# Issuing the softmax-difference step of a row block one half loop pass earlier in a differential-attention kernel

### Which function is being tuned?

```python
Q, K, V = proj(Wq), proj(Wk), proj(Wv)         # 8 heads, 2 x 128 wide
A1 = einsum('bhqd,bhkd->bhqk', Q1, K1) * scaling
A2 = einsum('bhqd,bhkd->bhqk', Q2, K2) * scaling
attn = softmax(A1, axis=-1) - lam * softmax(A2, axis=-1)
O = einsum('bhqk,bhkd->bhqd', attn, V)
O = O / sqrt(mean(O * O, axis=-1) + EPS) * rms_scale * (1 - LAMBDA_INIT)
attn_out = einsum('bne,de->bnd', O, Wo)
x = layernorm(x + attn_out)
x = layernorm(x + moe_ffn(x))                  # 16 experts, top 2, and a shared one
```

### Which lines change?

In every pass of the loop, the call of `emit_S_dve` moves from the middle of the next pass to the end of the unit's own pass. In the order of VectorE, the row factors and c1 of unit u now come behind the epilogue of unit u-2 in pass u, where they came behind the third copy of transposes in pass u+1. The instructions themselves, their buffers and their sizes stay.

```diff
@@ -624,8 +624,6 @@
             emit_S_span(u, 1)
         if prv:
             emit_TR(u - 2, 1, 2)
-        if 1 <= u <= NU:
-            emit_S_dve(u - 1)
         if cur:
             emit_S_span(u, 2)
         if prv:
@@ -636,6 +634,8 @@
         if prv:
             emit_PV(u - 2, 1)
             emit_epilogue(u - 2)
+        if cur:
+            emit_S_dve(u)
```

### Where does the old version spend its time?

How to read it: one execution, slowest core, us unless ns; L and a number is a source line. 1 busy time by engine, 2 the same in 40 slices (tenths; PEclk the granted TensorE clock), 3 DMA queues, 4 the chain that set the end, 5 groups by cost and what they waited for, 6 DMA issues and landing times.

```text
span 10347.1 us, 122942 instructions; the slowest of 8 cores (10325.1 to 10347.1 us)
## 1 busy us (share of the span) xinstructions
PE 7334.2 (71%) x39429; PEld 3742.1 (36%) x39429; DVE 4916.6 (48%) x7133; ACT 3204.9 (31%) x6026; POOL 2143.9 (21%) x480
## 2 busy tenths in 40 slices
PE   5887666666666666666665455997599769976996
PEld 2333444444444444444443222333233223322332
DVE  0001666666666666666665222444344434443444
ACT  1223555555555555555553220011110101010011
POOL 0001444444444444444443000000000000000000
PEclk9998777777777777777777777998799879987998
DMA  4212000000000000000001234332333233323331
GB/s 102 74 63 80 5 12 21 4 29 4 29 4 29 4 13 21 4 29 4 13 4 37 97 103 89 71 65 57 72 71 62 57 79 64 65 53 82 62 73 37
DMA packets 159430, 477.86 MB, mean 46 GB/s; under 512 B 8098, under 2 KB 81988, under 8 KB 122964
## 3 DMA queue, kind: packets, MB, share of 16 engines
q0 software_dynamic: 31424, 251.80, 12.8%
q1 hardware_dynamic: 127380, 218.20, 6.1%
HBM read 612.71 MB, written 109.05 MB: 70 GB/s over the span
## 4 chain that ended last, share of the span: by engine, by line
PE 56%; DVE 22%; issue 7%; DMA 7%; ACT 6%; DVEq 1%; another core or an unknown queue 1%; ACTq 0%; SPq 0%; POOL 0%; POOLq 0%
DVE AFr L529 12%; PE S1p L920 9%; PE S1p L933 9%; PE ovp L509 9%; PE trp L475 5%; PE S2p L959 5%; PE S2p L435 5%; PE S1p L286 4%; DVE AB L962 3%; ACT AB L451 3%; PE S1p L435 3%; PE S1p L689 2%; DMA AB<-OT 1%; DVE AFr L525 1%; PE S2p L326 1%
## 5 line engine op out<-in xcount | busy, mean ns | idle before, releaser
L558 POOL TENSOR_TENSOR AB<-AB 128x4096 bf16<-128x4096 bf16 x256 | 2027.3, 7919 | 3228.4 <-DVE AB L557 2518.0
L475 PE MATMUL trp<-AB 128*128 128x128 bf16 x8192 | 880.9, 283 | 1088.0 <-POOL AB L558 1084.8
L475 PEld LDWEIGHTS trp<-AB 128*128 128x128 bf16 x8192 | 783.2, 133 | 1355.0 <-issue 1319.0
L529 DVE TENSOR_TENSOR AFr<-AFr 128x256 f32<-128x256 f32 x256 | 1245.8, 4867 | 27.5 <-DVE AFr L525 0.9
L451 ACT ACTIVATE AB<-S1p 128x1024 bf16<-128x1024 f32 x1024 | 1047.9, 1023 | 647.3 <-PE S1p L435 579.0
L923 ACT ACTIVATE AB<-S1p 128x512 bf16<-128x512 f32 x512 | 305.7, 597 | 2917.6 <-PE S1p L920 2607.0
L435 PE MATMUL S1p<-AB 128*128 128x512 bf16 x2048 | 795.4, 479 | 527.3 <-ACT AB L451 438.8
L451 ACT ACTIVATE AB<-S2p 128x1024 bf16<-128x1024 f32 x1024 | 1047.6, 1023 | 95.2 <-ACT AB L451 1.5
L959 PE MATMUL S2p<-AB 128*128 128x512 bf16 x4096 | 976.4, 378 | 133.5 <-DVE AB L939 65.0
L484 DVE COPY AB<-trp 128x1024 bf16<-128x1024 bf16 x1024 | 708.4, 692 | 747.5 <-PE trp L475 655.6
L920 PE MATMUL S1p<-AB 128*128 128x512 bf16 x4096 | 1014.0, 392 | 38.1 <-DMA AB<-gw 38.1
(11 more groups left out here) (131 smaller groups left out, 5202.3 us busy)
## 6 DMA issues: line engine op xcount, KB each, us to landing
AB<-gw POOLq DMA_DIRECT2D x64, 1024.0 KB, 8.3
AB<-uw POOLq DMA_DIRECT2D x64, 1024.0 KB, 12.7
AB<-dw POOLq DMA_DIRECT2D x64, 1024.0 KB, 17.1
QTh<-AB SPq DMA_DIRECT2D x16, 1024.0 KB, 3.9
KTh<-AB SPq DMA_DIRECT2D x16, 1024.0 KB, 3.9
VH<-AB SPq DMA_DIRECT2D x32, 512.0 KB, 2.6
AB<-QTh SPq DMA_DIRECT2D x8, 2048.0 KB, 8.3
AB<-KTh SPq DMA_DIRECT2D x8, 2048.0 KB, 13.4
```

The costliest lines, as they stand in the source:

```text
L475: lambda e, kt=kt, dst=dst, sl=sl: e.transpose(dst[:, 128 * (kt % 8):128 * (kt % 8) + 128], ab(bE1[sl] + 128 * kt, 128), ab(bIDENT, 128)),
L529: sqm = p.add("vector", lambda e, fo=fo: e.tensor_tensor(af(fSQ, 256), af(fo, 256), af(fo, 256), ALU.mult), tag=f"squ{u}")
L558: c2 = p.add("gpsimd", lambda e, sl=sl, s3=u % 3: e.tensor_tensor(ab(bE1[s3], 4096), ab(bE1[s3], 4096), ab(bE2[sl], 4096), ALU.add), waits ...
```

### How long did it take before?

| | us |
|---|---|
| median of 2 timed runs (10913.86 to 10928.29) | 10921.08 |
| the profiled execution's own time | 10348.88 |
| its span, slowest core | 10347.1 |
| attention stage: units one after another, L529 first to last start | 983.2 to 5641.8 |

### What was predicted before the run?

A ring of waits, no full engine, bounds a unit; afterwards c2 7.92, epilogue 2.52 and row factors 2.56 make 13.0 us, plus 0.5 for copies: 13.5, 4.7 less in 256 units, about 1200 off 10921: 9720 us, range 9300 to 9980.

### What happened to the run time?

| | before | after |
|---|---|---|
| median of all timed runs, us | 10910.45 (10 runs) | 9925.57 (11 runs) |
| lowest timed run, us | 10347.74 | 9407.77 |
| ratio after to before, undisturbed runs | | 0.91, 95% interval 0.9055 to 0.9145 |
| span of core 7 in the profiled execution, us | 10347.1 | 9398.3 |
| one unit on core 7, us | 18.27 | 14.57 |

The kernel became faster by 9%. The two medians hold executions in which some cores were granted a lower TensorE clock late in the kernel; the ratio leaves those out. The lengths of a unit come from the attention stage, as first to last start of the epilogue's square (L529) over 255: before (5641.8 - 983.2) / 255, after (4699.1 - 983.7) / 255. In both kernels they differ by less than 0.1 us between cores. On core 7 the 255 units explain 4658.6 - 3715.4 = 943 us of the 949 us by which the span fell.

The account below looks back on a forecast made before the run.

Parts of the forecast that it names:

- waits tied to the GpSimd add c2: In a unit of 18.2 us, from one c2 to the next, a ring of waits bounds it and no engine is full.
- TensorE's 5.10 us of idle time until c2 ended: Transposes of the next pass need c2, so TensorE idles 5.10 us; the change was to end that wait.
- could still be held: In VectorE's epilogue, the square, stretched to 5.61 us, can still wait for c2, with the next c1 behind that epilogue.
- the ring that remains: VectorE's order after the change: c2 7.92, epilogue's end 2.52, row factors to c2 2.56, together 13.0 us a unit.
- copies that wait behind c1: On VectorE, copies of transposes now behind c1 hold up a transpose group; 0.5 us allowed, giving 13.5 us a unit.
- The rival: Transpose copies beside c2 are held by GpSimd like the square: 23.8 us a unit, near 12350 us; chance of slower 0.03.
- a falling TensorE clock: TensorE's clock may fall in the remaining gaps, making the gain less; no size given.

### Why was the prediction right, and where its sum was off?

**Direction: right; mechanism: right in part.** The prediction said that waits tied to the GpSimd add c2, and no full engine, bound a unit of attention, that no work is removed, and that starting c2 one half pass earlier takes a wait for it away. Measured: the ratio is 0.91, interval 0.9055 to 0.9145, and a unit fell from 18.27 to 14.57 us. What it had wrong is which of these waits set the pace, and what binds when they are gone.

**The main cause: c2 no longer runs beside the epilogue's square, nor stands ahead of its reader.** Before, VectorE's square of 128 x 256, with two SBUF inputs, came 2.5 to 4.2 us behind the start of c2 and took 4.87 us on average, until c2 was over; Ln, Exp and the next exponentials on ScalarE stood behind it. After, it takes 0.43 us, at most 0.46 in 256 on the slowest core. In the kernel before with the square alone freed (one factor read from PSUM) a unit takes 16.05 us, 2.2 less. With the reader of c2 alone moved a pass later it takes 18.25, no less. With both it takes 14.59, the unit of the change, though there a later VectorE step, the epilogue's last scaling, was still held beside c2 and took 2.4 us instead of 0.35. So the held square set the pace, and the waits for c2 lay 2.2 us behind it and were worth another 1.5 us only once the square was free. Two waits for c2 are left when the square alone is free, the transposes that read its output and the exponentials that need its input buffer back. The chain of waits of that kernel goes from c2 (48% of it) through the transposes and not through the exponentials; no run takes only one of the two away.

**The Trainium skill bears on this.** Its page "SBUF — State Buffer", section "Who interferes with whom", says that a VectorE instruction with two SBUF inputs contends with a GpSimd instruction that reads SBUF, and fully blocks if it comes second, while one with at most one SBUF input outside the two-port modes does not. The traces agree: 4.87 us beside c2 against 0.43 without it, and 0.48 us beside c2 for the PSUM-reading step just ahead.

**First step that failed: which wait it was.** The prediction led with TensorE's 5.10 us of idle time until c2 ended and named the end of that wait as what the change brings; the square, it said, could still be held. With TensorE's wait alone gone, a unit took 18.25 us as before: TensorE's wait for exponentials grew from 435.1 to 1628.7 us in the stage. The 5.10 us ran beside a longer path over VectorE and ScalarE. The chain of waits of the kernel before said so: the square had 12% of it over the whole span and 26% within the attention stage, more than any other line, and no GpSimd line was among the largest.

**Second step that failed: the ring that remains.** The prediction added c2 (7.92 us), the rest of the epilogue behind a square still held (2.52) and the row factors up to c2 (2.56) to 13.0 us, and 0.5 us for copies that wait behind c1. A unit takes 14.57. The square is never held, no engine waits for c2, and GpSimd idles some 5 to 7 us between two c2, so c2 is not in the ring at all. The sum has no term for TensorE, and TensorE is most of what binds: its transposes, scores and product with V are 59% of the chain of waits in the stage. From the epilogue the chain goes through Ln and Exp and then, in about seven units of ten, through the next exponentials to the scores; in the other three it goes through the row factors, c1 and the copy behind it, the copies that the prediction priced at 0.5 us. Cutting c1 to a quarter of its columns gave a unit of 13.87 us, letting Ln run without waiting 13.69, but the granted clock rose too, from 0.85 to 0.87 and to 0.92, so how much each link is worth stays open.

**Size: about 940 us where 1200 were forecast.** 4.7 us a unit were predicted, 3.7 came. The forecast of 9720 us took its 1200 from the median of 10921; the median measured is 9925.57, inside the range of 9300 to 9980, and from the lowest run of before to the lowest of after it is 10347.74 - 9407.77 = 940 us. The nearness is partly luck. The 13.5 us a unit came from a ring that does not bind, and the 943 us that the units gave, taken off the same 10921, would be 9978, only just inside the range.

**The rival: it did not come about.** Had c2 held the copies from PSUM as it held the square, a unit would have taken 23.8 us by the prediction's sum. All 1024 copies take 0.69 us, though three of the four in a unit now start beside c2.

**The clock: a smaller part, and in favour.** The prediction named a falling TensorE clock as a way to less gain. The mean granted clock of the stage rose from 0.78 (1000 to 5600 us) to 0.85 (1000 to 4600 us), and TensorE's busy time in a unit fell from 11.8 us (2981.5 of 4600) to 11.2 (2757.7 of 3600). By this estimate at most some 0.7 of the 3.7 us came through the clock; no run parts it from the waits.

### What carries over to other kernels?

When two engines stand still until the same instruction ends, the idle row that is easiest to see need not be the one that pays: follow the chain of waits, or free one of them alone before pricing it. When an instruction takes more than ten times its usual time in a row of the timeline (5.61 us where it takes 0.42 elsewhere), look for what runs beside it and ends just before it; move the two apart, or give the held one a PSUM operand, and look at every other instruction of its kind that the move brings next to the long one. When a wait is taken out, write down the next ring from the products and copies as well as from the engine that was waited for. An experiment on that ring can move the TensorE clock as well, so read the granted clock of each run before its gain is put down to one link.

### What did the runs show of the hardware that was not expected?

A VectorE step with one full-width SBUF input can be held by GpSimd too. The f32 tensor_scalar of 128 x 256 from SBUF to SBUF takes 0.35 us in the kernel after; in the kernel with the square from PSUM it falls beside c2, by its line:

```profile
L538 DVE TENSOR_SCALAR AFr<-AFr x256: 353/3208/3712, 987.3 to 5079.4; 128x256 f32<-128x256 f32 x128
```

Its median is 3.2 us there. The same operation in the form that also writes out its accumulator, the sum of squares (L533 there), falls beside the same c2 and keeps its 0.42 us:

```profile
L533 DVE TENSOR_SCALAR_CACHE_REDUCE AFr<-AFr 128x256 f32<-128x256 f32 x224 | 93.9, 419 | 27.6 <-DVE AFr L529 1.0
```

The Trainium skill, page "SBUF — State Buffer", section "Who interferes with whom", counts tensor_scalar, other than the form that also writes out its accumulator, among the operations that can take the shared port pair when their operands allow it. The traces agree: 3.2 us beside c2 and 0.35 without it, and 0.42 for the accumulator form.

The granted clock differs between neighbouring units with nearly the same idle time before them. The busy time of each engine in stretches of the kernel after, on core 3 (stretch, length, busy us by engine, granted clock, DMA share, GB/s):

```profile
2009.30:2015.50 6.20, 5.54 (x29) 3.17 (x30) 3.88 (x8) 4.36 (x8) 3.77 (x1) 0.54 0.00 0
...
2024.60:2030.00 5.40, 2.81 (x24) 1.64 (x25) 4.35 (x9) 3.35 (x6) 2.97 (x1) 1.00 0.15 50
```

The first follows 2.15 us of idle TensorE and runs near the lower level, 1.2 GHz; the second follows 2.33 us and runs at 2.4 GHz. From epilogue to epilogue, the unit with the slow stretch takes 2020.91 - 2005.81 = 15.1 us, the next one, whose second epilogue starts at 2035.27, 14.4.
